# A ring of ten turned tiles, packs in four copies for two thirds of the heads, SyncE's transfers as slots, constants first, a new order table

## The chip, the cores and the metric

The kernel runs on the eight cores of one Trainium2 chip. Sixteen graphs are shared out, two to a core, and no core speaks to another. The time is the device time of the slowest core, in microseconds (us). The engines are named as in the profile: PE is TensorE (PEld its weight loads), DVE is VectorE, ACT is ScalarE, POOL is GpSimd, SP is SyncE, which only issues transfers; "ACTq" and "SPq" are the DMA-issuing instructions of those engines.

## The reference

Each graph has 512 nodes of 384 features. The reference computes two blocks, each added to x.

```
h = relu(layernorm(x));  q, k, v = h @ Wq + bq, h @ Wk + bk, h @ Wv + bv      (12 heads of 32)
scores = q k^T / sqrt(32) + beta * adj, and -9e15 where adj <= 0
x = x + softmax(scores) v
h = relu(layernorm(x));  for each of two layers:
    a = softmax(h h^T / sqrt(384)) * adj, its rows divided by their sums
    ctx = upper(a) (h Wl + bl) + diag(a) (h Ws + bs) + lower(a) (h Wr + br)
    h = relu(layernorm(ctx) * gain + bias)
x = x + h
```

## The kernel before

One core's two graphs are called graph 0 and graph 1. Nodes go in 4 tiles of 128. A product that needs float32 accuracy is made of three float16 products: each operand is split into a high half and the rest, and high x high, high x rest and rest x high are summed (`split_product`, L439).

Attention is cut into 48 units for each graph: 3 thirds of 4 heads, 4 node tiles, 4 heads. A unit is one 128 x 512 tile of scores. VectorE adds the mask and takes the row maximum (`mask_scores`, L706, into the ring `sp` of five tiles), ScalarE takes the exponential (L591), PE turns the tile by four 128 x 128 transposes (`turn_probs`, L445), ScalarE or VectorE copies it out of PSUM into the ring `pt` of six turned tiles (`take_probs`, L603 or L718), and after four units a value step "pv" (L482) multiplies them with v, four heads in four column strips of the array. "ot" (L488) turns the result back, VectorE divides by the row sums (L826) and GpSimd adds it to x (L995). Scores of graph 0 are made from Q and K as they lie, 32 rows a head (`group_scores`, L537). For graph 1, Q and K are written to DRAM and read back by SyncE so that three copies of 32 rows lie under one another (high, high, rest against high, rest, high) and one product of 96 rows gives a tile (`scores`, L550).

The work of every engine is a list in program order. `SLOTS` holds for each piece of work (its kind, graph and number) a slot, a number on a scale on which unit n of both graphs (0 to 95) has slot n; `put` fills it, `LAGS` shifts a kind on one engine, and each engine walks through the slots and does what stands in its list (`ORDER`). The kinds: "la" and "lb" are the two halves of a layer norm, with the inverse root on GpSimd between them (L925, L928); "h1" and "xt" turn a normalised tile; "qk" and "v" are the projections; "wm", "wr" and "wv" split weights; "co" converts the constants beta and the biases; "mk" makes a mask tile; "u", "ex", "en" and "wt" are the second block's scores, exponential, division and turn; "pr" its projections; "cx" its product; "fo" the final sum. An engine never leaves its order: an instruction whose semaphore is late holds up all that stand behind it. Five sets say who does what: `VECTOR_TAKES` (turned tiles copied by VectorE, else ScalarE), `VECTOR_HIGH` (mixing weights rounded by VectorE, else ScalarE), `POOL_MASKS`, `POOL_BLOCKS` and `POOL_SUMS` (masks, triangular blocks and final sums on GpSimd), `ACT_DIVIDES`.

At the start PE runs 12 products that warm it up (L566), and one more before each of the later "h1" pieces. SyncE requests x tiles 0 and 2, the first thirds of WQ and WK, the first mask tile, WV, the rest of WQ and WK, and then its remaining transfers in a fixed order; ScalarE requests x tiles 1 and 3, then the biases (`col_t`) and `beta_t`; GpSimd requests the six weights of the second block (`load_weight`, L952) between its own operations. The "co" step, which waits for both constants, stands first in ScalarE's list, before "h1". V's weight is split by GpSimd in three steps (L933, L935, L937). WQ and WK are staged in `pt`.

## Time and profile before

| | us |
|---|---|
| three runs | 308.35, 309.01, 309.84; median 309.01 |
| the profiled execution, device time | 308.84 |
| its span, slowest core (core 1) | 307.1 |
| spans of the eight cores | 303.6 to 307.1 |
| busy in the span: PE, PEld | 286.4 (93%), 189.2 (62%) |
| busy: DVE, ACT, POOL | 251.4 (82%), 178.1 (58%), 144.7 (47%) |

The device time is 1.7 us above the span, which runs from the first to the last instruction of the core. A busy share is an average over the whole span. Matmuls overlap, so the start of one and the start of the next tell what one takes; the duration of one in a row is that from its start to its last result. "Idle before" stands in brackets behind an instruction, with what ended it.

### The profile page before, as it was taken

How to read it: one execution, taken by the hardware profiler on the slowest of the kernel's cores; microseconds unless marked ns; L12 is line 12 of the kernel's file. 1: busy time of each engine (PE TensorE's matmuls, PEld its weight loads, DVE VectorE, ACT ScalarE, POOL GpSimd, SP SyncE). 2: the span in 40 equal slices, each digit the busy share in tenths (PEclk: the TensorE clock that was granted, in tenths of full speed). 3: DMA queues.
4: the chain of work that ended last, by engine and by line, in shares of the span. 5: the costliest groups of instructions: out<-in, count | busy, mean ns of one | idle time of the engine just before them, and what ended most of it. 6: DMA issues, size and time to landing. Idle time of an engine off the chain costs nothing.

```text
span 307.1 us, 7224 instructions; the slowest of 8 cores (303.6 to 307.1 us)
## 1 busy us (share of the span) xinstructions
PE 286.4 (93%) x2566; PEld 189.2 (62%) x2566; DVE 251.4 (82%) x693; ACT 178.1 (58%) x428; POOL 144.7 (47%) x194
## 2 busy tenths in 40 slices
PE   6499999999999999999999999999999989999980
PEld 2364666656666776767667767776664655665650
DVE  3668899988996895998788968989885798859796
ACT  1335889978898765477547637766633271216400
POOL 4499868624586462132402230337485025521681
PEclk9989999999999999999999999999999999999997
DMA  6995102367465100000000000030011000000002
GB/s 155 290 335 172 61 0 80 113 167 222 91 229 156 51 3 0 2 3 1 2 0 2 0 2 1 3 137 2 29 40 40 0 0 2 1 2 0 3 19 83
DMA packets 11395, 19.21 MB, mean 63 GB/s; under 512 B 1248, under 2 KB 7648, under 8 KB 11232
## 3 DMA queue, kind: packets, MB, share of 16 engines
q1 hardware_dynamic: 9920, 14.81, 15.6%
q0 software_dynamic: 864, 3.54, 4.0%
q10 hardware_dynamic: 576, 0.40, 0.6%
q8 instruction: 21, 0.34, 0.5%
q14 instruction: 14, 0.11, 0.1%
HBM read 15.60 MB, written 3.15 MB: 61 GB/s over the span
## 4 chain that ended last, share of the span: by engine, by line
PE 77%; DVE 12%; POOL 3%; DMA 3%; issue 2%; ACT 1%; ACTq 0%; POOLq 0%; DVEq 0%
PE ps L439 28%; PE ps L445 20%; PE ps L522 9%; PE ps L482 8%; PE ps L495 6%; PE ps L550 3%; PE ps L537 3%; DMA beta_t<-in_beta 3%; DVE u_sb L847 1%; DVE sp L706 1%; POOL wd L415 1%; POOL h L982 1%; DVE xn L766 1%; DVE u_sb L836 1%; PE ps L488 1%
## 5 line engine op out<-in xcount | busy, mean ns | idle before, releaser
L439 PE MATMUL ps<-w,ht 128*128 128x384 f16 x432 | 75.9, 326 | 0.1
L591 ACT ACTIVATE sp<-sp,neg_max 128x512 f32<-128x512 f32 x96 | 69.1, 722 | 6.4 <-DVE neg_max L706 6.2
L706 DVE CUSTOM_DVE_ANT_0 sp<-ps,maskb 128x512 f32<-128x512 f32 x96 | 64.2, 684 | 9.0 <-PE ps L550 6.8
L445 PE MATMUL ps<-ident,sp 128*128 128x128 f32 x384 | 58.0, 277 | 1.1 <-issue 0.5
L439 PEld LDWEIGHTS ps<-w,ht 128*128 128x128 f16 x432 | 42.0, 98 | 25.9 <-issue 0.5
L603 ACT ACTIVATE pt<-ps 128x512 f32<-128x512 f32 x77 | 45.7, 595 | 18.3 <-PE ps L445 16.6
L982 POOL TENSOR_TENSOR h<-hf,h 128x384 f16<-128x384 f32 x32 | 29.5, 930 | 55.7 <-ACT h L662 55.7
L445 PEld LDWEIGHTS ps<-ident,sp 128*128 128x128 f32 x384 | 44.1, 141 | 14.5 <-issue 7.7
L995 POOL TENSOR_TENSOR x_res<-x_res,o_n 128x128 f32<-128x128 f32 x24 | 11.0, 462 | 38.0 <-DVE o_n L826 37.8
L662 ACT ACTIVATE h<-hf 128x384 f16<-128x384 f32 x32 | 16.5, 520 | 18.6 <-DVE hf L875 18.6
L522 PE MATMUL ps<-h,wt 128*128 128x384 f16 x144 | 26.7, 326 | 0.0
L439 PE MATMUL ps<-h_t,w 128*128 128x512 f16 (+1 forms) x135 | 26.6, 357 | 0.0
L482 PE MATMUL ps<-pt,v_nat 128*32 128x128 f32 x768 | 25.9, 276 | 0.3 <-issue 0.3
L482 PEld LDWEIGHTS ps<-pt,v_nat 128*32 128x32 f32 x768 | 19.5, 109 | 6.8 <-issue 5.3
L928 POOL TENSOR_TENSOR ln_rs<-ln_ve,minus_half 128x1 f32<-128x1 f32 x32 | 20.7, 647 | 2.7
L925 POOL TENSOR_SCALAR ln_ve<-ln_mv 128x1 f32<-128x1 f32 x32 | 7.8, 243 | 30.1 <-DVE ln_mv L749 28.9
L495 PE MATMUL ps<-ht 128*128 128x512 f16 (+3 forms) x144 | 21.4, 299 | 0.0
L624 ACT ACTIVATE u_sb<-u_sb,u_neg 128x512 f32<-128x512 f32 x16 | 11.4, 713 | 17.1 <-PE ps L445 17.1
L836 DVE TENSOR_SCALAR_CACHE_REDUCE u_sb<-ps 128x512 f32<-128x512 f32 x16 | 11.0, 690 | 11.8 <-PE ps L495 6.5
L639 ACT ACTIVATE ht<-ps 128x384 f16<-128x384 f32 x16 | 7.7, 487 | 21.9 <-PE ps L445 21.9
L522 PEld LDWEIGHTS ps<-h,wt 128*128 128x128 f16 x144 | 14.0, 98 | 8.9
L875 DVE SCALAR_TENSOR_TENSOR hf<-ps,row_t 128x384 f32<-128x384 f32 x32 | 17.3, 549 | 2.5 <-PE ps L439 2.5
(95 smaller groups left out, 505.0 us busy)
## 6 DMA issues: line engine op xcount, KB each, us to landing
maskb<-in_adj SPq DMA_DIRECT2D x8, 256.0 KB, 8.4
adj_mix<-in_adj SPq DMA_DIRECT2D x2, 1024.0 KB, 6.4
row_t<-in_rows SPq DMA_DIRECT2D x1, 1920.0 KB, 18.3
adj_mix<-in_weights POOLq DMA_DIRECT2D x3, 576.0 KB, 5.8
u_sb<-in_weights POOLq DMA_DIRECT2D x3, 576.0 KB, 4.6
out<-x_res SPq DMA_DIRECT2D x8, 192.0 KB, 1.9
q_pack<-heads SPq DMA_DIRECT2D x9, 128.0 KB, 3.0
k_pack<-heads SPq DMA_DIRECT2D x9, 128.0 KB, 3.1
```

The lines of the kernel that those rows point to most:

```text
L439: last = nc.tensor.matmul(dst, left(c, a), right(c, b), start=(n == 0), stop=(n == len(terms) - 1))
L445: last = nc.tensor.transpose(dst[:, nodes(j)], src(j), ident[:, :])
L482: last = nc.tensor.matmul(dst[HD * g:HD * g + HD, 0:P], v_nat[:, c, P * m + HD * g:P * m + HD * g + HD], pt[:, (G * k + g) % PT_RING, node ...
L495: last = nc.tensor.matmul(dst[:, P * t:N], ht[:, a, c, nodes(t)], ht[:, bb, c, P * t:N], start=(c == 0 and a == bb), stop=(c == C - 1 and ...
L522: last = nc.tensor.matmul(dst[:, 0:D], lhs, h16[:, side, bb, c, :], start=(n == 0), stop=(n == 3 * len(terms) - 1))
L591: nc.scalar.activation(sp[:, r, :], sp[:, r, :], ACT.Exp, bias=neg_max[:, n:n + 1], scale=-1.0, accum_out=z_att[:, n:n + 1]).then_inc(expe ...
L603: nc.scalar.activation(pt[:, n % PT_RING, :], ps[:, TURN_BANKS[n % 2], :], ACT.Copy).then_inc(pt_ready[0], 1)
L662: nc.scalar.activation(h16[:, mat, 0, t, :], hf[:, mat, :], ACT.Copy).then_inc(pr_hi, 1)
L706: nc.vector.tensor_tensor_reduce(sp[:, r, :], ps[:, bank, :], maskb[:, t, :], -SCORE_SCALE, BIG, ALU.add, ALU.min, neg_max[:, n:n + 1]).th ...
L875: nc.vector.scalar_tensor_tensor(out=hf[:, mat, :] if mat < 2 else hs[:, t, :], in0=src[:, 0:D], scalar=1.0 / W_SCALE, in1=row_t[:, b_mix( ...
L928: nc.gpsimd.tensor_tensor(ln_rs[:, norm, t:t + 1], ve, minus_half[:, :], ALU.pow).then_inc(ln_inv[norm], 1)
L982: nc.gpsimd.tensor_tensor(h16[:, mat, 1, t, :], hf[:, mat, :], h16[:, mat, 0, t, :], ALU.subtract).then_inc(pr_lo, 1)
```

## The change

Rings: `pt` has ten tiles (an exponential tile now stands at its number over both graphs, modulo ten), `sp` six. The packs hold two thirds of the heads at a time instead of three, in four copies (high, high, rest, rest against high, rest, high, rest: the product has 128 rows and also sums rest x rest); the last third is written over the first, after the first third's 16 scores of graph 1.

Constants first: ScalarE requests `col_t` and `beta_t` first, then x tile 3 and the first third of WK; SyncE requests x tiles 0 to 2 and the first third of WQ. "co" moves from slot -108.8 to -30.2, behind the third "h1" on ScalarE.

SyncE's later transfers are slots of the table as well: "x1" (x of graph 1), "rw" (the biases and gains of the second block), "wl" (the six weights, until now on GpSimd), "sl" (Q or K of graph 1 to DRAM), "pk" (read back in copies; until now one step with "sl"), "ad" (adjacency for the second block) and "mm" (mask tiles of graph 1). Their order is: x1, wl 3, wl 4, wl 5, sl 0, wl 6, wl 7, mm 0, pk 0, mm 1, sl 1, mm 2, pk 1, sl 2, sl 3, rw, wl 8, sl 4, mm 3, pk 2, ad 0, pk 3, pk 4, sl 5, pk 5, ad 1.

The order table is written anew, with new lags and new sets. Of the sets: `VECTOR_TAKES` has 10 and 3 tiles instead of 13 and 6, `VECTOR_HIGH` 3 weights instead of 5, `POOL_BLOCKS` 5 instead of 9, `POOL_MASKS` 6 instead of 7, `POOL_SUMS` 5 instead of 4, `ACT_DIVIDES` 6 instead of 7. PE's number of instructions is the same. From the table, the rows that the prediction speaks of, and the rest of the diff:


```diff
--- before.py
+++ after.py
@@ -34,8 +34,9 @@
 STEPS = UNITS // G
 LAYERS = 2
 MATS = 3
-PT_RING = 6
-SP_RING = 5
+PT_RING = 10
+SP_RING = 6
+PACK_RING = 2
 
 W_SCALE = 16.0
 SCORE_SCALE = 1.0 / (sqrt(HD) * W_SCALE * W_SCALE)
@@ -43,7 +44,7 @@
 TEMPER = 1.0 / sqrt(D)
 LN_EPS, CTX_EPS, SUM_EPS = 1e-5, 1e-12, 1e-10
 BIG = 3.0e38
-COPIES = 3
+COPIES = 4
 PACK = 16 * COPIES
 
 WQ, WK, WV = 0, 1, 2
@@ -99,52 +100,61 @@
         SLOTS[kind, b, first + k] = slot
 
 
-put("co", 0, -108.8)
...
-put("wm", 0, -50.2, -29.4)
-put("wm", 0, 9.8, 16, 19.4, 26, 33, 37.7, first=3)
...
-put("qk", 0, -16.5, -11.8, 3.1, 5.4, 8, 11.8)
-put("wv", 0, -64.3)
-put("mk", 0, -58.4, -37.4, -0.8, 5)
-put("v", 0, -8.9, -5.4, -5.4, 1.1)
-put("wl", 0, -108.9, -1.3, 10.7, 17.4, 21.9, 27, first=3)
...
-put("mk", 1, 42.1, 47.2, 49.8, 55)
...
-put("pv", 0, 7.1, 10.5, 14.3, 19.4, 22.9, 27.2, 31.7, 36.2, 39.3, 42, 47, 49.3)
-put("ot", 0, 8.8, 12.9, 22.6, 25.2, 28.8, 33.1, 37.1, 40.8, 41.7, 45.5, 50.4, 50.5)
...
-put("pv", 1, 54.2, 58.1, 63.4, 68.4, 71.2, 75, 79.3, 82.1, 87.7, 91.1, 94.5, 106)
-put("ot", 1, 58.8, 59.7, 67.4, 75.2, 77, 78.4, 80.9, 85.6, 89, 93.9, 97.1, 110)
...
+put("co", 0, -30.2)
...
+put("wm", 0, -64.8, -38.4)
+put("wm", 0, 6.7, 21.6, 25, 33.8, 34.6, 54.5, first=3)
...
+put("qk", 0, -26.2, -24.2, -12.2, 4.2, 8.5, 12.2)
+put("wv", 0, -102.2)
+put("mk", 0, -100.6, -96.7, -91.9, -61.1)
+put("v", 0, -19.7, -16.5, -0.3, -0.1)
+put("x1", 0, -399.9)
+put("wl", 0, -129.6, -106.7, -100.4, -67.7, -64.7, 38.1, first=3)
+put("rw", 0, 32.9)
+put("sl", 1, -79.7, -35.2, 1.3, 24.3, 39.9, 169.3)
+put("pk", 1, -48.7, -8.4, 74.8, 95.3, 161.6, 180.2)
+put("ad", 0, 75.6)
+put("ad", 1, 240.7)
+put("mm", 1, -62.8, -46.3, -13.1, 71.1)
...
+put("mk", 1, 30.9, 49.5, 49.8, 57.6)
...
+put("pv", 0, 7.3, 10.2, 15.4, 18.8, 27.2, 31.6, 34.8, 38.6, 44.2, 44.3, 46.7, 50.8)
+put("ot", 0, 11.4, 18.9, 20.9, 27.5, 29, 35.8, 38.9, 40.7, 45.7, 46.4, 47.7, 54.2)
...
+put("pv", 1, 54.2, 59.7, 66.5, 66.5, 74.2, 74.3, 81.3, 87.2, 87.3, 92.6, 97.1, 107.2)
+put("ot", 1, 64.5, 68.4, 70.7, 74, 76.4, 80.1, 87.7, 88.4, 88.5, 95.2, 101.6, 108.3)
...
 
 
 LAGS = {
-    "act": {"h1": -0.3, "qk": 1.1, "pv": 1.3, "xt": 0.3, "pr": 1.9, "wt": 0.3, "wm": -5.2, "ex": -0.1},
-    "dve": {"h1": 0.8, "qk": 1.3, "v": 0, "pv": -2.4, "ot": 0.3,
-            "xt": 0.3, "u": 0.4, "pr": 0.4, "wt": 0.3, "cx": 0.5, "ex": 0.7},
-    "pool": {"ot": 0, "pr": 1.2, "wt": 1.2, "wm": 0},
+    "act": {"h1": 0.5, "qk": 1.1, "pv": 1, "xt": 0.4, "pr": 1.7, "wt": 0.8, "wm": 1.6, "ex": 1.1},
+    "dve": {"h1": 0.8, "qk": 1.3, "v": 1.4, "pv": 4.2, "ot": 0.1,
+            "xt": 0.3, "u": -0.1, "pr": 0.1, "wt": -0.4, "cx": 0.2, "ex": 1.3},
+    "pool": {"ot": -0.5, "pr": 0.9, "wt": 0.8, "wm": 1.5},
 }
 
 
@@ -185,7 +195,7 @@
 
 def arrange():
     global ORDER, BANKS, SLOT_RANGE
-    ORDER = {engine: in_slots(engine) for engine in ("pe", "act", "dve", "pool")}
+    ORDER = {engine: in_slots(engine) for engine in ("pe", "act", "dve", "pool", "sp")}
     every = [n for order in ORDER.values() for n, _ in order]
     SLOT_RANGE = range(min(every), max(max(every), B * UNITS + 1) + 1)
     BANKS = place_banks()
@@ -194,19 +204,19 @@
 arrange()
 
 
-VECTOR_TAKES = [{0, 9, 13, 15, 17, 20, 22, 25, 28, 32, 35, 39, 41}, {7, 10, 20, 28, 31, 39}]
-
-
-
-ACT_DIVIDES = {(1, 0), (1, 1), (1, 2), (1, 3), (1, 4), (1, 5), (1, 6)}
-
-POOL_BLOCKS = {(0, 1), (0, 5), (0, 6), (0, 7), (1, 2), (1, 3), (1, 4), (1, 6), (1, 7)}
-
-POOL_MASKS = {(0, 0), (0, 1), (0, 2), (0, 3), (1, 0), (1, 2), (1, 3)}
-
-POOL_SUMS = {(0, 0), (0, 1), (0, 2), (1, 0)}
-
-VECTOR_HIGH = {(0, 0), (0, 2), (0, 3), (0, 4), (0, 5)}
+VECTOR_TAKES = [{7, 13, 15, 19, 23, 26, 31, 35, 39, 44}, {7, 33, 38}]
+
+
+
+ACT_DIVIDES = {(1, 0), (1, 1), (1, 2), (1, 4), (1, 5), (1, 6)}
+
+POOL_BLOCKS = {(0, 4), (0, 7), (1, 2), (1, 4), (1, 7)}
+
+POOL_MASKS = {(0, 0), (0, 1), (0, 2), (0, 3), (1, 0), (1, 2)}
+
+POOL_SUMS = {(0, 0), (0, 1), (0, 2), (0, 3), (1, 0)}
+
+VECTOR_HIGH = {(0, 1), (0, 2), (0, 3)}
 
 
 def pieces_to(per, b, k):
@@ -241,8 +251,8 @@
             return ctx.enter_context(nc.semaphore(name))
 
         w16 = sb("w16", [P, 3 + MATS * LAYERS, C, 2, D], F16)
-        q_pack = sb("q_pack", [COPIES * HD, H, N], F16)
-        k_pack = sb("k_pack", [COPIES * HD, H, N], F16)
+        q_pack = sb("q_pack", [COPIES * HD, PACK_RING * G, N], F16)
+        k_pack = sb("k_pack", [COPIES * HD, PACK_RING * G, N], F16)
         qk_split = sb("qk_split", [P, 2, 2, N], F16)
         v_nat = sb("v_nat", [P, T, D])
         h1_t = sb("h1_t", [P, 2, C, N], F16)
@@ -481,7 +491,7 @@
                         for g in range(G):
                             last = nc.tensor.matmul(dst[HD * g:HD * g + HD, 0:P],
                                                     v_nat[:, c, P * m + HD * g:P * m + HD * g + HD],
-                                                    pt[:, (G * k + g) % PT_RING, nodes(c)], start=(c == 0),
+                                                    pt[:, (UNITS * b + G * k + g) % PT_RING, nodes(c)], start=(c == 0),
                                                     stop=(c == T - 1), tile_position=(0, HD * g))
                 elif kind == "ot":
                     pe.wait_ge(emptied["pv"], STEPS * b + k + 1)
@@ -546,7 +556,7 @@
                     for w in range(2):
                         wait_packed(pe, 1, w, m)
                 pe.wait_ge(masked, UNITS + n - len(SCORE_BANKS) + 1)
-                h = G * m + g
+                h = G * (m % PACK_RING) + g
                 nc.tensor.matmul(ps[:, SCORE_BANKS[n % len(SCORE_BANKS)], :], q_pack[:, h, nodes(t)], k_pack[:, h, :],
                                  start=True, stop=True).then_inc(scored, 1)
 
@@ -600,7 +610,7 @@
                 if UNITS * i + n >= PT_RING:
 
                     act.wait_ge(filled["pv"], STEPS * i + (n - PT_RING) // G + 1)
-                nc.scalar.activation(pt[:, n % PT_RING, :], ps[:, TURN_BANKS[n % 2], :], ACT.Copy).then_inc(
+                nc.scalar.activation(pt[:, (UNITS * i + n) % PT_RING, :], ps[:, TURN_BANKS[n % 2], :], ACT.Copy).then_inc(
                     pt_ready[0], 1)
 
             def step(kind, b, k):
@@ -677,10 +687,11 @@
                 nc.scalar.activation(w16[:, j, :, 0, of], staged(j)[:, :, of], ACT.Copy, scale=W_SCALE).then_inc(
                     mix_hi[0] if j in MIX_WEIGHTS else w_hi[j], 1)
 
-            for t in range(1, T, 2):
-                nc.scalar.dma_start(x_res[:, 0, t, :], by_tile(x, 0)[:, t, :]).then_inc(x_loaded[t], 16)
             nc.scalar.dma_start(col_t[:, :, :], cols).then_inc(const_dma, 16)
             nc.scalar.dma_start(beta_t[:, 0:1], beta).then_inc(const_dma, 16)
+            nc.scalar.dma_start(x_res[:, 0, T - 1, :], by_tile(x, 0)[:, T - 1, :]).then_inc(x_loaded[T - 1], 16)
+            nc.scalar.dma_start(staged(WK)[:, :, FIRST], weight_source(WK)[:, :, FIRST]).then_inc(
+                w_loaded[stage_of(WK)], 16)
             for n in SLOT_RANGE:
                 if 0 <= n + EXP_AHEAD < B * UNITS:
                     exps(*divmod(n + EXP_AHEAD, UNITS))
@@ -715,7 +726,7 @@
                     wait_staging_read(dve)
                 if UNITS * i + n >= PT_RING:
                     dve.wait_ge(filled["pv"], STEPS * i + (n - PT_RING) // G + 1)
-                nc.vector.tensor_copy(pt[:, n % PT_RING, :], ps[:, TURN_BANKS[n % 2], :]).then_inc(pt_ready[1], 1)
+                nc.vector.tensor_copy(pt[:, (UNITS * i + n) % PT_RING, :], ps[:, TURN_BANKS[n % 2], :]).then_inc(pt_ready[1], 1)
 
             def make_mask(b, t):
                 dve.wait_ge(consts, NCONST)
@@ -945,12 +956,6 @@
                 nc.gpsimd.tensor_tensor(w16[:, j, :, 1, :], staged(j), w16[:, j, :, 0, :],
                                         ALU.subtract).then_inc(mix_lo, 1)
 
-            def load_weight(j):
-                if j > WV + 1:
-
-                    pool.wait_ge(*((w_lo[WV], 1) if j == WV + 2 else (mix_lo, j - MIX_WEIGHTS[0] - 1)))
-                nc.gpsimd.dma_start(staged(j), weight_source(j)).then_inc(w_loaded[stage_of(j)], 16)
-
             def make_mask(b, t):
                 due = sum(w in POOL_MASKS for w in pieces_to(T, b, t))
                 pool.wait_ge(consts, NCONST)
@@ -966,9 +971,7 @@
                 nc.gpsimd.tensor_tensor(maskb[:, t, :], maskb[:, t, :], mask_t, ALU.add).then_inc(mask_ready[1], 1)
 
             def step(kind, b, k):
-                if kind == "wl":
-                    load_weight(k)
-                elif kind == "wm" and k in MIX_WEIGHTS:
+                if kind == "wm" and k in MIX_WEIGHTS:
                     mix_weight_lo(k)
                 elif kind == "mk" and (b, k) in POOL_MASKS:
                     make_mask(b, k)
@@ -1014,16 +1017,28 @@
 
         @block.sync
         def _(sp_q):
+            def load_weight(j):
+                if j > WV + 1:
+
+                    sp_q.wait_ge(*((w_lo[WV], 1) if j == WV + 2 else (mix_lo, j - MIX_WEIGHTS[0] - 1)))
+                sp_q.dma_start(staged(j), weight_source(j)).then_inc(w_loaded[stage_of(j)], 16)
+
+            def spill(b, k):
+                sp_q.wait_ge(emptied["qk"], PER["qk"] * b + k + 1)
+                sp_q.dma_start(heads[b, k], split_of(b, k)).then_inc(spilled[b][k % 2][k // 2], 16)
+
             def pack(b, k):
 
 
                 w, m = k % 2, k // 2
-                sp_q.wait_ge(emptied["qk"], PER["qk"] * b + k + 1)
-                sp_q.dma_start(heads[b, k], split_of(b, k)).then_inc(spilled[b][w][m], 16)
                 sp_q.wait_ge(spilled[b][w][m], 16)
+                if m >= PACK_RING:
+
+                    sp_q.wait_ge(scored, UNITS + G * T * (m - PACK_RING + 1))
+                to = G * (m % PACK_RING)
                 dst = q_pack if w == 0 else k_pack
-                for r, half in enumerate((0, 0, 1) if w == 0 else (0, 1, 0)):
-                    sp_q.dma_start(dst[HD * r:HD * r + HD, G * m:G * m + G, :],
+                for r, half in enumerate((0, 0, 1, 1) if w == 0 else (0, 1, 0, 1)):
+                    sp_q.dma_start(dst[HD * r:HD * r + HD, to:to + G, :],
                                    heads[b, k, :, half, :].rearrange("(g e) n -> e g n", g=G)).then_inc(
                                        packed[b][w][m], 16)
 
@@ -1044,10 +1059,9 @@
                 wait_both(sp_q, fin, POOL_SUMS, T, b, t)
                 sp_q.dma_start(by_tile(out, b)[:, t, :], x_res[:, b, t, :]).then_inc(stored, 16)
 
-            for t in range(0, T, 2):
+            for t in range(T - 1):
                 sp_q.dma_start(x_res[:, 0, t, :], by_tile(x, 0)[:, t, :]).then_inc(x_loaded[t], 16)
-            for j in (WQ, WK):
-                sp_q.dma_start(staged(j)[:, :, FIRST], weight_source(j)[:, :, FIRST]).then_inc(w_loaded[stage_of(j)], 16)
+            sp_q.dma_start(staged(WQ)[:, :, FIRST], weight_source(WQ)[:, :, FIRST]).then_inc(w_loaded[stage_of(WQ)], 16)
             load_mask(0, 0)
             sp_q.dma_start(staged(WV), weight_source(WV)).then_inc(wv_loaded, 16)
             for j in (WQ, WK):
@@ -1055,18 +1069,26 @@
             sp_q.dma_start(row_t[:, BV, :], rows[:, BV, :]).then_inc(bv_loaded, 16)
             for t in range(1, T):
                 load_mask(0, t)
-            sp_q.dma_start(x_res[:, 1, :, :], by_tile(x, 1)).then_inc(x1_loaded, 16)
-            sp_q.dma_start(row_t[:, BV + 1:, :], rows[:, BV + 1:, :]).then_inc(rows_loaded, 16)
-            pack(1, 0)
-            pack(1, 1)
-            pack(1, 2)
-            pack(1, 3)
-            load_adj(0)
-            for t in range(T):
-                load_mask(1, t)
-            pack(1, 4)
-            pack(1, 5)
-            load_adj(1)
+            def step(kind, b, k):
+                if kind == "x1":
+                    sp_q.dma_start(x_res[:, 1, :, :], by_tile(x, 1)).then_inc(x1_loaded, 16)
+                elif kind == "rw":
+                    sp_q.dma_start(row_t[:, BV + 1:, :], rows[:, BV + 1:, :]).then_inc(rows_loaded, 16)
+                elif kind == "wl":
+                    load_weight(k)
+                elif kind == "sl":
+                    spill(b, k)
+                elif kind == "pk":
+                    pack(b, k)
+                elif kind == "ad":
+                    load_adj(b)
+                elif kind == "mm":
+                    load_mask(b, k)
+
+            for n in SLOT_RANGE:
+                for late in range(2):
+                    for s in ORDER["sp"].get((n, bool(late)), ()):
+                        step(*s)
             for b in range(B):
                 for t in range(T):
                     store(b, t)
```

## Rows read from the trace of the kernel before

**Rows 1.** Stages: length, busy PE, PEld, DVE, ACT, POOL; clock, DMA share, GB/s

```profile
0.00:15.00 15.00, 8.06 (x36) 4.08 (x37) 7.35 (x17) 4.15 (x9) 6.97 (x20) 0.96 0.81 222
15.00:25.00 10.00, 9.84 (x78) 6.18 (x76) 6.13 (x9) 2.84 (x4) 9.39 (x7) 0.89 1.00 327
25.00:97.00 72.00, 70.10 (x810) 44.83 (x806) 66.03 (x173) 63.41 (x159) 48.27 (x49) 1.00 0.41 120
97.00:214.00 117.00, 116.92 (x1074) 82.24 (x1073) 98.06 (x295) 75.09 (x188) 39.81 (x61) 1.00 0.06 19
214.00:250.00 36.00, 33.82 (x275) 22.15 (x274) 28.40 (x83) 16.56 (x37) 17.12 (x25) 1.00 0.07 23
295.00:307.10 12.10, 3.65 (x23) 1.96 (x21) 9.05 (x19) 0.52 (x1) 4.96 (x8) 0.87 0.18 65
```

**Rows 2.** Spans of the cores, the fastest

```profile
core 0: 303.6 us, clock 0.991
```

**Rows 3.** Slowest core in order of time: start, us, engine, line, [idle before, releaser]

```profile
10.93 0.21 ACT L616 ACTIVATE col<-col_t 128x6 f32<-128x6 f32 x1 [6.94 <-DMA beta_t<-in_beta]
...
12.25 0.39 PE L566 MATMUL ps<-tri 128*128 128x512 f16 x1 [3.75 <-DVE h_t L797]
...
13.98 1.15 POOL L933 TENSOR_SCALAR u_sb<-u_sb 128x1152 f32<-128x1152 f32 x1 [3.63 <-DMA u_sb<-in_weights]
...
16.63 2.37 POOL L937 TENSOR_TENSOR w<-u_sb,w 128x1152 f16<-128x1152 f32 x1
...
19.57 1.63 PE L439 MATMUL ps<-w,h_t 128*128 128x384 f16 x9
...
24.39 0.83 PE L537 MATMUL ps<-qk_split 32*128 32x512 f16 x12
...
27.95 0.83 PE L537 MATMUL ps<-qk_split 32*128 32x512 f16 x12 [0.33 <-DVE neg_max L706]
```

**Rows 4.** The same places on core 0, TensorE

```profile
16.68 4.55 PE L439 MATMUL ps<-w,h_t 128*128 128x384 f16 x27 [0.46 <-POOL w L937]
...
21.16 0.83 PE L537 MATMUL ps<-qk_split 32*128 32x512 f16 x12
```

**Rows 5.** TensorE around a value step, slowest core

```profile
59.51 0.27 PE L488 MATMUL ps<-ident,o_t 128*128 128x128 f32 x1
59.71 1.08 PE L482 MATMUL ps<-pt,v_nat 128*32 128x128 f32 x32
60.72 1.09 PE L445 MATMUL ps<-ident,sp 128*128 128x128 f32 x8
61.65 0.59 PE L439 MATMUL ps<-h_t,w 128*128 128x512 f16 x2
```

**Rows 6.** Durations by line: count | busy us, mean ns | idle before

```profile
L718 DVE COPY pt<-ps 128x512 f32<-128x512 f32 x19 | 13.0, 684 | 0.2 <-PE ps L445 0.2
...
L603 ACT ACTIVATE pt<-ps 128x512 f32<-128x512 f32 x77 | 45.7, 595 | 18.3 <-PE ps L445 16.6 <-PE ps L482 1.2
...
L952 POOL DMA_DIRECT2D adj_mix<-in_weights x3 | 2.7, 903 | 0.6 <-POOL w L945 0.6
...
L787 DVE TENSOR_SCALAR w<-adj_mix 128x1152 f16<-128x1152 f32 x3 | 4.0, 1345 | 0.0
```

**Rows 7.** The hand-over to the second graph, slowest core

```profile
67.78 1.25 SPq L1026 DMA_DIRECT2D k_pack<-heads  x3
...
85.84 0.68 DVE L706 CUSTOM_DVE_ANT_0 sp<-ps,maskb 128x512 f32<-128x512 f32 x1
...
92.65 0.38 PE L550 MATMUL ps<-k_pack,q_pack 96*128 96x512 f16 x1
```

**Rows 8.** DMA issues of the page: count, KB each, median us to landing

```profile
k_pack<-heads SPq DMA_DIRECT2D x9, 128.0 KB, 3.1
```

**Rows 9.** TensorE's waits in the last stage, slowest core

```profile
234.11 0.52 PE L445 MATMUL ps<-ident,xn 128*128 128x128 f32 x3 [0.77 <-DVE xn L763]
...
249.90 0.63 PE L445 MATMUL ps<-ident,u_sb 128*128 128x128 f32 x4 [1.00 <-ACT u_sb L631]
```

54 lines of the change are left out of this document (28 added, 26 removed).

## The prediction, made before the changed kernel was timed

> **What bounds the kernel now.** I read the share of busy time by stage first, then the waits in order of time, then durations by line. TensorE (PE) is the bound: from 97 to 214 us it is busy 116.92 of 117 us, from 25 to 97 us 70.10 of 72 [rows 1]. So an edit there pays only if it takes a wait or work from PE. What is left lies at both ends. At the start the slowest core's ScalarE waits 6.94 us for the constant beta, which is queued behind two tiles of x; the evictions of the first turned tiles stand behind it, and PE idles 3.75 us [rows 3]. But PE's path then goes through another wait: GpSimd gets V's weights at 13.98, its last of three steps begins at 16.63 and takes 2.37, and only then, at 19.57, does PE begin the V product; the first scores follow at 24.39 [rows 3]. On core 0 PE reaches that product early and waits 0.46 us for GpSimd (16.68), first scores at 21.16 [rows 4]; its span is 303.6 against 307.1 of core 1 [rows 2]. The 3.2 us between the two starts are nearly the 3.5 between the spans: what starts late ends late, as PE has no slack in between. At the end (214 to 250) PE idles 2.18 us [rows 1], 0.77 and 1.00 of it in two waits [rows 9]; the last 12.1 us belong to VectorE (9.05 busy, PE 3.65) [rows 1].
>
> The profiled execution took 308.84 us for a span of 307.1; the median of the three runs is 309.01, 0.17 above it. I make the sum against 308.84 and add 0.17.
>
> **The change part by part.**
>
> Start, constants first. The beta wait goes and with it PE's 3.75 us. What is late next is V's weight. SyncE's queue holds as many bytes ahead of it as before (a tile of x came, the first third of K's weight, 192 KB, went to ScalarE's queue), and ScalarE's queue as many as before. So V lands as before, and GpSimd ends at 16.63 + 2.37 = 19.00 on core 1; PE followed 0.57 later [rows 3], on core 0 it was waiting [rows 4]. I let it follow in 0.15: -0.4. From V to the scores core 1 needs 4.82, core 0 4.48 [rows 3, 4]: the difference is a wait for an eviction of Q or K, which is now done early, -0.3. The order puts a Q product (9 matmuls of 512 columns) in the place of a V product (9 of 384) there: work brought forward, 0 in sum. Bounds: -3.75 if V is not the bound, +1 if the queues bring V late. Taken: -0.7.
>
> One could hope for more from the second queue. If it ran beside SyncE's, V would stand behind 192 KB less, at the 327 GB/s of 15 to 25 us [rows 1] 0.6 us sooner. The Trainium skill, DMA: Bandwidth & Descriptors, section Issuing engines are not separate DMA queues, says that transfers of all issuing engines run on the same 16 DMA engines and interleave, so that a second issuer saves issue time alone; by it the gain is 0. The row sides with it: beta, 4 bytes a partition, was on ScalarE's own queue and still ended ScalarE's wait only at 10.93 [rows 3]. I take 0.
>
> After the first scores PE waits 0.33 us for VectorE's mask operations before the second group (27.95) [rows 3]. Two V products now stand between the groups where one stood, 1.6 us more of work (as the one at 19.57): -0.3 (bounds 0 and -0.4).
>
> Pairs of value products. The new table puts "pv" steps back to back four times (8 and 9; 2 and 3, 4 and 5, 7 and 8 of the second graph). In the trace a turn by itself takes (61.65 - 60.72)/8 = 0.116 us; the one ahead of a pv lasts 59.71 - 59.51 = 0.20, and the pv, eight rounds of four strips, 1.01 against 8 x 0.116 = 0.93 [rows 5]. So going into and out of the four-strip form costs about 0.16 to 0.2, and a pair saves one of each: 4 x 0.16 = -0.65 (bounds 0 and -0.8).
>
> Packs. The fourth copy adds 6 transfers to SyncE (1.25/3 = 0.42 us of issue each [rows 7]) and makes the product 128 rows deep instead of 96; its columns stay 512, so PE takes 0 (bounds -0.2 and +0.2, as 48 of them run). The two-slot ring adds a wait to SyncE before the last thirds (16 scores of graph 1 issued); behind it stand one spill, one pack and the last adjacency load, all needed a third of a graph later: 0, cover some 40 us of PE's work.
>
> SyncE's slots. Six weight loads leave GpSimd (0.90 us each, 5.4) [rows 6]; GpSimd is busy 48.27 of 72 us [rows 1], so that alone buys 0. The new order ties graph 1's mask loads (after units 35, 39, 43, 47 of graph 0) in between spills and packs. The K pack of the first third now stands behind the third mask load: unit 43's mask operation ends at 85.84 + 0.68 = 86.5; one load and four pack issues at 0.42 put the last issue at 88.2, and at 3.1 us to landing [rows 8] it is there at 91.3. PE wants it at 92.65 [rows 7]. Margin 1.3 us on medians; bounds 0 and +3.5 (a landing twice as long ends at 94.4, the mask tile's 256 KB ahead add 0.8, and PE may come 1 us earlier). Taken: +0.2. GpSimd's first mask of graph 1 moves ahead to slot 30 and waits for unit 35 and the load; behind it queue the sums of heads and two weight splits. VectorE needs the second of those sums only at slot 45, so I take 0. The rows' 1.9 MB go from the start to slot 32, 20 slots before their use: 0.
>
> Rings and shares. Ten turned tiles and six score tiles let ScalarE and VectorE run further ahead. In 25 to 97 us VectorE loses 3 turned tiles (0.684) and 2 weight roundings (1.345), -4.7; ScalarE gets 3 tiles (0.595) and one rounding (at most 1.345), +3.1 [rows 6]. VectorE goes from 66.0 to 61.3 of 72, ScalarE from 63.4 to 66.5 [rows 1]: the fuller of the two stays at 92%. PE's idle time there is 1.90, less the 0.3 counted above; I take a third of the rest, -0.5 (bounds -1.4, and +3.4 as in the rival below). Later VectorE also gets four mask blocks, eight operations on half a tile each, at most 8 x 0.684, and loses 3 tiles, 2.05 [rows 6]; it has 19 us spare of 117 there [rows 1]: 0 (bounds -0.5 and +0.5). The other moves between the engines (one mask, one division, one final sum) are one operation each: 0, with the same cover.
>
> End. Graph 1's value step 10 now stands behind the last turn of the exponentials and its output turn behind two products of the mixing, so that nothing waits there, and GpSimd takes the root for the last tile ahead of two subtractions, so that the 0.77 wait for that tile goes [rows 9]: -0.77 and 0.4 of the remaining idle of 214 to 250 [rows 1]; the last output turn right behind its own value step makes PE wait for a copy by ScalarE, which I estimate at 0.45 (a lone turn takes 0.27 from start to end [rows 5], the copy is of its size). -0.7 (bounds -1.5 and +0.5). The 1.00 wait for a division stays: its chain on VectorE is unchanged. The tail has the same operations in another order: 0 (bounds -0.5 and +0.5).
>
> Sum: -0.7 - 0.3 - 0.65 + 0.2 - 0.5 - 0.7 = -2.65; 308.84 - 2.65 + 0.17 = 306.4.
>
> **The rivals.**
>
> (1) V's weights land sooner or were not the bound: the whole 3.75 goes instead of 0.7, -3.05 more: 303.3. Against it: core 0's wait for GpSimd.
>
> (2) The half clock moves. On core 1 PE's 3.75 idle us [rows 3] were followed by a lower clock: 0.96 of full over the first 15 us and 0.89 over the next 10 [rows 1], so for a part of them the lower level, 1.2 GHz, and the V product was reached late for it. With Q and K done early PE now waits before V, and a fall of clock there would slow V, Q and the scores, which are on the path. The rows give 10 x 0.11 = 1.1 us lost in 15 to 25 and 15 x 0.04 = 0.6 before: +1.7 on the forecast, 308.1. The Trainium skill, TensorE: Matmul & The Clock Gate, section The HAM clock gate, says that a throttled clock is the default and activity lifts it; by it the new wait would be such a lapse. Core 0, which waited at that place for 0.46 us [rows 4], made the scores in 4.48 us, faster than core 1, so the chance is small.
>
> (3) SyncE hands over late: the K pack costs its bound of 3.5: 306.4 + 3.3 = 309.7, no change. It decides where the landing exceeds 4.4 us after the last issue.
>
> (4) The other side: ScalarE becomes the bound in the first graph. It was busy 88% with PE saturated; if the 12% idle are needed for its in-order waits, 66.5 us of work take 66.5/0.88 = 75.6 us, +3.5, and the gain of 0.5 is lost: 306.4 + 4.0 = 310.4, slower than before. For it: each exponential stands ahead of evictions that PE waits for. Against it: VectorE ran the same stage at 92%. It decides where ScalarE is over about 92% busy and PE's idle time in the stage is over 4 us.
>
> **How the numbers follow.** Forecast 0.52 (own range 305.0 to 307.5), rival 1 0.08, rival 2 0.10, rival 3 0.15, rival 4 0.15. Predicted 306.4; the range 303.3 to 310.4 runs from rival 1 to rival 4 and leaves out 2 in 10. Measurement tells 0.5%, 1.55 us, from no change: faster is under 307.5 (nearly all of the forecast, rival 1, and a little of 2, some 0.58), slower is over 310.6 (half of rival 4, some of 3, and what none of them names: 0.15), the rest 0.27.
>
> **What would show it.** Beta's wait on ScalarE is gone and PE's first V product starts within 0.2 us of GpSimd's last step; first scores still near 4.5 to 4.9 us after it. Adjacent value steps lie 0.2 us closer. PE idle in 25 to 97 under 1.5 us, in 214 to 250 near 1.4. The first product on the packed tiles follows its predecessor without a wait. The forecast is wrong if the first scores do not come earlier, if PE idles over 3 us in the first graph, or if the K pack is what ends its wait.

## The result, and the profile after

Beside the kernel before on one chip the changed kernel took 307.76 us (median) against 308.54, a ratio of 0.9955 (95% interval 0.9937 to 0.9973); in a second comparison 308.30 against 309.43, 0.9964 (0.9940 to 0.9989). Ratios and means leave out the executions in which cores ran in a slower state, so that a ratio isn't that of the two medians. So it is 1.1 to 1.4 us faster by the ratios, 0.8 and 1.1 by the medians, where 2.65 were forecast. The profiled execution took 305.44 us with a span of 303.5 (core 5). It is the quickest of all twenty, so that spans below are also given as means over the runs of a comparison.

The stages of the changed kernel's slowest core, in the columns of [rows 1]:

```profile
0.00:15.00 15.00, 9.78 (x66) 5.33 (x67) 7.34 (x18) 4.57 (x10) 6.81 (x20) 1.00 0.80 219
15.00:25.00 10.00, 8.39 (x54) 3.97 (x53) 6.90 (x8) 3.33 (x5) 9.46 (x6) 1.00 0.79 251
25.00:97.00 72.00, 70.03 (x814) 45.87 (x813) 61.91 (x171) 66.69 (x166) 41.26 (x45) 1.00 0.34 91
97.00:214.00 117.00, 116.95 (x1084) 83.58 (x1082) 102.35 (x301) 79.35 (x195) 40.31 (x54) 1.00 0.18 52
214.00:250.00 36.00, 33.52 (x271) 21.54 (x270) 28.54 (x86) 15.21 (x33) 17.43 (x24) 1.00 0.05 18
295.00:303.50 8.50, 0.51 (x4) 0.10 (x1) 6.02 (x12) 0.00 (x0) 3.70 (x5) 0.79 0.26 93
```

TensorE still bounds it: 116.95 of 117 us. From 25 to 97 us it idles 1.97 us, hardly better than the 1.90 of before; from 214 to 250 it idles 2.48, where 1.4 were expected and 2.18 stood before.

The start of the same core in order of time answers [rows 3]:

```profile
9.24 0.55 PE L455 MATMUL ps<-ident,xn 128*128 128x128 f32 x3 [1.36 <-DVE xn L774]
...
11.40 0.20 ACT L626 ACTIVATE col<-col_t 128x6 f32<-128x6 f32 x1
...
13.29 1.15 POOL L944 TENSOR_SCALAR u_sb<-u_sb 128x1152 f32<-128x1152 f32 x1 [3.15 <-DMA u_sb<-in_weights]
...
15.74 2.36 POOL L948 TENSOR_TENSOR w<-u_sb,w 128x1152 f16<-128x1152 f32 x1
...
18.25 3.09 PE L449 MATMUL ps<-w,h_t 128*128 128x384 f16 x18 [1.61 <-POOL w L948]
...
23.21 0.83 PE L547 MATMUL ps<-qk_split 32*128 32x512 f16 x12
```

Beta's wait is gone: ScalarE converts the constants without one. TensorE now reaches the V product early and waits 1.61 us for GpSimd, and starts 0.15 after it, as the forecast had it.

The hand-over to graph 1 answers [rows 7]: SyncE's requests and TensorE on core 5.

```profile
72.84 0.34 SPq L1049 DMA_DIRECT2D maskb<-in_adj  x1
73.23 1.85 SPq L1041 DMA_DIRECT2D q_pack<-heads  x4
77.70 0.36 SPq L1049 DMA_DIRECT2D maskb<-in_adj  x1
78.10 0.43 SPq L1028 DMA_DIRECT2D heads<-qk_split  x1
83.77 0.33 SPq L1049 DMA_DIRECT2D maskb<-in_adj  x1
84.15 1.84 SPq L1041 DMA_DIRECT2D k_pack<-heads  x4
86.04 0.91 SPq L1028 DMA_DIRECT2D heads<-wt  x2
86.99 0.47 SPq L1076 DMA_DIRECT2D row_t<-in_rows  x1
87.50 0.69 SPq L1024 DMA_DIRECT2D u_sb<-in_weights  x1
...
89.37 0.30 PE L498 MATMUL ps<-ident,o_t 128*128 128x128 f32 x1
90.79 0.38 PE L560 MATMUL ps<-k_pack,q_pack 128*128 128x512 f16 x1 [1.12 <-DMA k_pack<-heads]
```

K's spill (78.10) stands behind the second mask load and its pack (84.15) behind the third, each of which waits for a unit of graph 0. Its last transfer begins at 85.57 and lands 5.1 us later, not 3.1 (the last line of the view of these four; the 3.1 of [rows 8] is counted in the same way, from a transfer's own issue), and TensorE waits for it: 1.12 us here.

```profile
DMA to landing us min/median/max: 3.4/4.3/5.1
```

From the start of graph 0's last mask operation to the first packed product the eight timelines show 1.27, 1.28, 1.47, 1.68, 2.35, 2.56, 2.86 and 2.93 us (in the second comparison up to 4.13), against 1.10 on every core before. By the profile this is the wait that took the place of others.

### The profile page after: what moved, and what is told of

Same layout as the page of the kernel before. It is cut to its first block, busy times and chain, and to the rows that moved or that the text cites. A ratio compares the mean times of both kernels' runs of the same rounds, so it can differ in the third digit from the quotient of the medians.

```text
span 303.5 us, 7229 instructions; the slowest of 8 cores (301.2 to 303.5 us)
## 1 busy us (share of the span) xinstructions
PE 283.3 (93%) x2566; PEld 188.1 (62%) x2566; DVE 251.0 (83%) x695; ACT 183.2 (60%) x436; POOL 136.2 (45%) x178
## 3 DMA queue, kind: packets, MB, share of 16 engines
HBM read 16.39 MB, written 3.15 MB: 64 GB/s over the span
## 4 chain that ended last, share of the span: by engine, by line
PE 69%; DVE 11%; POOL 9%; DMA 5%; issue 3%; SPq 1%; ACT 1%; DVEq 0%; POOLq 0%; ACTq 0%
PE ps L449 24%; PE ps L455 16%; PE ps L532 11%; PE ps L505 6%; PE ps L492 6%; PE ps L560 4%; DMA u_sb<-in_weights 3%; POOL hs L965 3%; DMA k_pack<-heads 2%; POOL maskb L971 2%; PE ps L547 2%; DVE sp L717 1%; POOL maskb L968 1%; DVE ln_st L758 1%; DVE xn L777 1%
## 5 line engine op out<-in xcount | busy, mean ns | idle before, releaser
L455 PE MATMUL ps<-ident,sp 128*128 128x128 f32 x384 | 57.0, 276 | 0.5 <-issue 0.2
L613 ACT ACTIVATE pt<-ps 128x512 f32<-128x512 f32 x83 | 49.3, 596 | 11.1 <-PE ps L455 10.4
L985 POOL TENSOR_TENSOR h<-hf,h 128x384 f16<-128x384 f32 x32 | 31.0, 979 | 55.2 <-ACT h L672 55.2
L998 POOL TENSOR_TENSOR x_res<-x_res,o_n 128x128 f32<-128x128 f32 x24 | 11.7, 492 | 55.9 <-DVE o_n L837 55.9
L449 PE MATMUL ps<-h_t,w 128*128 128x512 f16 (+1 forms) x135 | 25.2, 336 | 0.4 <-DVE h_t L808 0.4
L492 PE MATMUL ps<-pt,v_nat 128*32 128x128 f32 x768 | 25.1, 275 | 0.4 <-DVE pt L729 0.4
L560 PE MATMUL ps<-k_pack,q_pack 128*128 128x512 f16 x48 | 18.2, 380 | 1.1 <-DMA k_pack<-heads 1.1
L601 ACT ACTIVATION_READ_ACCUMULATOR sp<-sp,neg_max 128x1 f32 x96 | 19.3, 201 | 0.0
## 6 DMA issues: line engine op xcount, KB each, us to landing
row_t<-in_rows SPq DMA_DIRECT2D x1, 1920.0 KB, 12.2
```

The costliest lines, as they stand in the source:

```text
L449: last = nc.tensor.matmul(dst, left(c, a), right(c, b), start=(n == 0), stop=(n == len(terms) - 1))
L455: last = nc.tensor.transpose(dst[:, nodes(j)], src(j), ident[:, :])
L492: last = nc.tensor.matmul(dst[HD * g:HD * g + HD, 0:P], v_nat[:, c, P * m + HD * g:P * m + HD * g + HD], pt[:, (UNITS * b + G * k + g) % P ...
L560: nc.tensor.matmul(ps[:, SCORE_BANKS[n % len(SCORE_BANKS)], :], q_pack[:, h, nodes(t)], k_pack[:, h, :], start=True, stop=True).then_inc(s ...
L601: nc.scalar.activation(sp[:, r, :], sp[:, r, :], ACT.Exp, bias=neg_max[:, n:n + 1], scale=-1.0, accum_out=z_att[:, n:n + 1]).then_inc(expe ...
L613: nc.scalar.activation(pt[:, (UNITS * i + n) % PT_RING, :], ps[:, TURN_BANKS[n % 2], :], ACT.Copy).then_inc(pt_ready[0], 1)
```

## The experiments

Beside each ratio stands the mean span over all cores and runs, and the mean of the slowest core, in us. "Half-clock share" is the share of core executions with a mean granted clock under 0.9885; in the traces these are cores with a stretch at 1.2 GHz instead of 2.4 near the start, and in e3, e4 and e5 also cores that fell to it behind the wait for the K pack.

| kernel | ratio to the kernel before (95%) | mean core | slowest core |
|---|---|---|---|
| kernel before, beside e1 to e4 | | 305.60 | 307.52 |
| e1, kernel before again | 1.0006 (0.9986 to 1.0026) | 305.41 | 307.37 |
| e2, packs ahead of the masks | 0.9964 (0.9942 to 0.9986) | 304.25 | 306.19 |
| e3, fillers at the start | 1.0023 (1.0001 to 1.0046) | 304.96 | 307.90 |
| e4, V's weight first | 0.9963 (0.9938 to 0.9987) | 303.87 | 306.32 |
| kernel before, beside e5 to e8 | | 305.49 | 307.55 |
| e5, changed kernel again | 0.9964 (0.9940 to 0.9989) | 304.25 | 306.31 |
| e6, K's spill ahead | 0.9870 (0.9835 to 0.9904) | 302.44 | 303.62 |
| e7, e6 with V first and fillers | 0.9886 (0.9853 to 0.9919) | 302.38 | 304.08 |
| e8, kernel before with constants first | 0.9990 (0.9968 to 1.0012) | 305.78 | 307.38 |
| kernel before, beside e9 to e12 | | 305.45 | 307.47 |
| e9, e6 again | 0.9860 (0.9829 to 0.9891) | 302.45 | 303.45 |
| e10, e9 with the pairs undone | 0.9972 (0.9950 to 0.9993) | 305.14 | 306.45 |
| e11, e9 with a later last turn | 0.9897 (0.9867 to 0.9928) | 303.41 | 304.40 |
| e12, e9 with shorter rings | 1.0010 (0.9987 to 1.0033) | 306.42 | 307.80 |

Theory A: the gain that is missing is lost to the K pack. Theory B: it is lost to the half clock at the start (the second rival of the prediction).

### e1 and e5: both kernels again

> The kernel before once more, for the span and clock of every core in every run. In the changed kernel 42% of 144 core executions had a mean clock under 0.9885, with a mean span of 304.5 us against 302.9 of the others. If the half clock at the start is what ate the gain (theory B), the kernel before has clearly fewer such cores, under 30%, and a mean core span near 305.0, so that the cores' mean fell by more than the slowest core's. If it is the K pack and the end stage (theory A), the share is the same, near 40%, and mean and slowest core moved alike by 1.2 to 1.6 us.

> The changed kernel once more beside runs of the kernel before on the same chip, for the spans of all cores. Ratio 0.9955; mean core span 1.3 to 2.0 us under that of the kernel before. Theory A (K pack late): from the last mask of graph 0 to the first packed product between 1.3 and 3 us, differing by core, against 1.1 on every core of the kernel before. Theory B (more half clock at the start): the share of core executions with a mean clock under 0.9885 is clearly above the 0.38 of the kernel before.

The half-clock share was 0.38 in the kernel before (0.35 in e1, 0.35 beside e5) and 0.49 in the changed one (0.42 in the first comparison): a little more, if anything. But a core that had it took 306.74 against 304.89 us before, 1.85 longer (1.96 beside e5), and in the changed kernel 304.80 against 303.72, 1.08 longer (in the first comparison 304.49 against 302.98, 1.51). So the half clock became cheaper. Mean and slowest core both fell by 1.24, so it isn't the slowest cores alone that lose. B does not explain it.

### e2: packs ahead of the masks

```diff
-put("mm", 1, -62.8, -46.3, -13.1, 71.1)
+put("mm", 1, -8.3, -8.2, -8.1, 71.1)
```

> The changed kernel with the packs of the first third requested before the mask tiles of graph 1. Theory A (the K pack comes late on most cores: from the last mask of graph 0 to the first packed product 1.28 us on the two quickest cores, 1.5 to 2.9 on the others): that time is 1.3 us or less on every core, the mean core span falls from 303.6 to about 302.8, ratio to the kernel before about 0.993. Theory B (only the clock matters): no change, 0.9955.

The wait for the pack went: 1.27 to 1.32 us on all eight cores. The time stayed. SyncE, GpSimd and VectorE of the slowest core show why:

```profile
68.26 0.43 SPq L1028 DMA_DIRECT2D heads<-qk_split  x1
75.15 1.72 SPq L1041 DMA_DIRECT2D k_pack<-heads  x4
76.91 10.40 SPq L1049 DMA_DIRECT2D maskb<-in_adj  x3
...
81.49 1.93 POOL L965 TENSOR_SCALAR hs<-maskb 128x512 f32<-128x512 f32 x1 [11.77 <-issue]
...
93.88 0.29 DVE L837 TENSOR_TENSOR o_n<-ps,rz_att 128x128 f32<-128x128 f32 x1 [2.62 <-POOL x_res L998]
```

SyncE now waits 6.4 us for K's spill to land before it may request the pack, and the first mask goes out at 76.91 instead of 72.84. GpSimd, which makes that mask in the middle of its list, stands idle for 11.77 us (7.43 on core 5 of the changed kernel); behind it queue two weight splits and the sums of heads, and VectorE waits 2.62 us for one of those. Between the first and the last packed product TensorE now idles 1.16 us in the mean of the cores, 0.05 in the changed kernel. The wait was passed on to a longer queue. This alone didn't settle A.

### e6 and e9: K's spill ahead of the masks, its pack behind the first

The spill of K needs only the evicted product, which is there before 67 us (below, SyncE issues it without a wait). It goes ahead of the first mask load, so that SyncE needn't wait for it afterwards; the pack goes right behind Q's.

```diff
-put("sl", 1, -79.7, -35.2, 1.3, 24.3, 39.9, 169.3)
-put("pk", 1, -48.7, -8.4, 74.8, 95.3, 161.6, 180.2)
+put("sl", 1, -79.7, -63, 1.3, 24.3, 39.9, 169.3)
+put("pk", 1, -48.7, -48.6, 74.8, 95.3, 161.6, 180.2)
```

> The changed kernel with K's spill ahead of the first mask load of graph 1 and K's pack right behind Q's; the mask loads keep their times. Theory A (the K pack is late because its spill and it stand behind waits for units 40 and 44, and moving it ahead with its spill only passed the wait on to the masks): K pack issued near 77, packed product 1.3 us behind the last mask of graph 0 on every core, the first mask of graph 1 as soon as in the changed kernel; core mean 0.8 us lower than in the changed kernel, ratio 0.993. Rival C (the transfers of that stretch are slow wherever they stand, as the spill took 6.4 us to land when moved ahead with the masks behind it): a mask or a pack is late again, ratio 0.9955 or above.

> The version with K's spill ahead once more, as the base of the next three. Theory A: ratio 0.987 again, mean core span 3 us under the kernel before, 1.3 us from the last mask of graph 0 to the first packed product on every core. If the five runs of it so far were lucky (theory C): nearer 0.993.

The slowest core of e6, SyncE and TensorE:

```profile
66.91 0.48 SPq L1028 DMA_DIRECT2D heads<-qk_split  x1
74.28 0.34 SPq L1049 DMA_DIRECT2D maskb<-in_adj  x1
74.66 1.86 SPq L1041 DMA_DIRECT2D q_pack<-heads  x4
76.56 2.24 SPq L1041 DMA_DIRECT2D k_pack<-heads  x4
79.13 6.43 SPq L1049 DMA_DIRECT2D maskb<-in_adj  x2
...
90.95 0.38 PE L560 MATMUL ps<-k_pack,q_pack 128*128 128x512 f16 x1
```

The pack is issued 7.6 us sooner, no mask moves, and the product follows without a wait: 1.27 or 1.28 us behind the last mask on all eight cores, in both runs. The mean core fell by 1.81 us against e5 and the slowest by 2.69, more than the 0.8 expected. (The wait itself is 1.21 us in the mean of e5's profiled cores.) A holds, and two moved entries make a kernel that beats both: 305.60 and 305.03 us, ratios 0.987 and 0.986.

The four transfers don't land faster in e6. This is their view on its core 5, to be set beside the one above:

```profile
DMA to landing us min/median/max: 4.0/4.1/4.9
```

Over the eight cores the last of the four takes 3.7 to 5.5 us from its issue to its landing in the changed kernel, 3.6 to 6.7 in e5 and 4.0 to 6.0 in e6; in the kernel before the last of three took 2.5 to 3.4. What the edit gives is time: in the changed kernel the last transfer is requested 3.35 us before the last mask operation ends, and the product can follow that by 0.59, so 3.9 us cover a landing of 4.6 (mean); in e6 it is requested 12.2 us before, and the pack has landed 6 to 8 us before that mask operation ends, on every core.

What makes the landing long is not settled. The DMA columns (last two) of the stretch in which the transfers are under way, first in the changed kernel's core 5, then in e6's:

```profile
87.00:91.00 4.00, 2.88 (x66) 2.44 (x59) 2.31 (x9) 3.79 (x11) 2.52 (x4) 1.00 1.07 280
```

```profile
78.00:84.00 6.00, 6.00 (x73) 3.87 (x72) 4.50 (x13) 6.00 (x15) 5.44 (x5) 1.00 0.77 175
```

In the changed kernel the pack shares the engines with the spills, the rows (1.9 MB) and a weight that SyncE requests within 3 us behind it, and they are full (1.07). That the rows, though requested later on the same queue, slow it is one reading; no run moves the rows alone, and e6 speaks against it as the only cause: there Q's pack stands right ahead and a mask load behind, the engines are not full (0.77), and the pack takes as long.

### e3, e4 and e7: an earlier start

e3, more fillers in TensorE's waits; e4, V's weight ahead of the first mask tile:

```diff
+                if (kind, b) == ("h1", 0) and k:
+                    warm((0, 6, 4, 3)[k])
+                elif (kind, b, k) == ("qk", 0, 0):
+                    warm(2)
                 dst = take_bank(kind, b, k)
...
-                    if (kind, b) == ("h1", 0) and k:
-                        warm(WARM_BETWEEN)
```

```diff
-            load_mask(0, 0)
             sp_q.dma_start(staged(WV), weight_source(WV)).then_inc(wv_loaded, 16)
+            load_mask(0, 0)
```

> The changed kernel with more filler products (6, 4, 3 and 2 instead of 1, 1, 1 and 0) in TensorE's waits of the start, the result of none of which is used. Theory B: no half clock near 12 us on any core, the mean core span falls by 0.7 (42% of 1.7 us) and the slowest core's by 1.5, ratio about 0.9905. Theory A: the half clock goes but GpSimd's split of V's weight covers most of it; the traces show 0.2 to 0.9 us on the path of the four cores that had it, so the mean falls 0.25 and the slowest core's 0.5, ratio about 0.994.

> The changed kernel with V's weight requested ahead of the first mask tile. If V's weight bounds the start, as forecast, it lands 256 KB at about 327 GB/s, 0.8 us, sooner, TensorE's first V product and the first scores come 0.8 us sooner on every core and the ratio is about 0.993. Rival: the bytes of all queues are shared out so that the order on one queue changes little: V's landing and the ratio stay (0.9955). A third: V is sooner but something behind it (masks, Q and K) is then late: first product of V sooner, first scores not.

Neither of e3's expectations held; e4's ratio stayed, as its rival said. The fillers did what they should at the start: no core of the profile fell to the half clock there. But from the last mask to the packed product 1.5 to 3.7 us passed, and core 6 shows what follows:

```profile
92.43 0.38 PE L562 MATMUL ps<-k_pack,q_pack 128*128 128x512 f16 x1 [2.21 <-DMA k_pack<-heads]
```

and, of the same core, the next 4.6 us in the columns of [rows 1]:

```profile
92.40:97.00 4.60, 4.57 (x46) 3.53 (x47) 3.77 (x13) 1.98 (x5) 1.74 (x5) 0.63 0.93 247
```

TensorE waits 2.21 us for the pack and then runs 4.6 us at a mean granted clock of 0.63, most of it at 1.2 GHz, with work queued. Over the runs of e3 a quarter of the core executions had a low mean clock and took 307.15 us against 304.19. In e4 V landed at 12.3 us in the mean of the cores (12.7 and 13.2 in the changed kernel), but the first scores came at 22.92 (22.97 and 23.45 there; in e3 23.55), so the start gained little or nothing, and the time from mask to packed product rose to 2.8 to 4.6 us on seven cores. Why the hand-over takes longer in both than in the changed kernel is open.

e7 has both edits (5, 3 and 2 fillers) on top of e6:

> As the run before, and V's weight requested ahead of the first mask tile, and fillers of 5, 3 and 2 products instead of 1, 1 and 1 at the start. Theory A: with the K pack out of the way what the start gains stays: another 0.8 us from V and 0.3 from the half clock, ratio 0.989 to 0.990, few cores with a half clock before 20 us. Rival C: the earlier start makes a transfer near 90 us late by as much, ratio 0.993 or above.

With the pack out of the way the fillers took the half-clock share to 0.05, and no core waited for the pack. Yet the mean core is that of e6, 302.38 against 302.44. So the two edits together are worth less than 0.1 us in the mean of the cores once the pack is in time (the slowest core is 0.46 longer); our 1.1 us for the two was wrong. TensorE waits for GpSimd at the V product either way; whether one edit gains what the other costs was not taken apart.

### e8: constants first, by itself

The kernel before with the changed one's requests at the start and "co" at slot -31.

```diff
-put("co", 0, -108.8)
+put("co", 0, -31)
...
-            for t in range(1, T, 2):
-                nc.scalar.dma_start(x_res[:, 0, t, :], by_tile(x, 0)[:, t, :]).then_inc(x_loaded[t], 16)
             nc.scalar.dma_start(col_t[:, :, :], cols).then_inc(const_dma, 16)
             nc.scalar.dma_start(beta_t[:, 0:1], beta).then_inc(const_dma, 16)
+            nc.scalar.dma_start(x_res[:, 0, T - 1, :], by_tile(x, 0)[:, T - 1, :]).then_inc(x_loaded[T - 1], 16)
+            nc.scalar.dma_start(staged(WK)[:, :, FIRST], weight_source(WK)[:, :, FIRST]).then_inc(
+                w_loaded[stage_of(WK)], 16)
...
-            for t in range(0, T, 2):
+            for t in range(T - 1):
...
-            for j in (WQ, WK):
-                sp_q.dma_start(staged(j)[:, :, FIRST], weight_source(j)[:, :, FIRST]).then_inc(w_loaded[stage_of(j)], 16)
+            sp_q.dma_start(staged(WQ)[:, :, FIRST], weight_source(WQ)[:, :, FIRST]).then_inc(w_loaded[stage_of(WQ)], 16)
```

> The kernel before with the start of the changed one: constants requested first, x tiles and the first thirds shared out as there, the step that converts the constants behind the third turned tile on ScalarE. By the forecast's step (V's weight is late next): beta's wait is gone, TensorE's first V product follows GpSimd's split by 0.15, -0.7 us, ratio 0.9977. Rival 1 (V is not the bound): 2 us or more, ratio 0.993 or below. A third possibility: nothing is won where a core's start is bound by V already, so that only the slowest core gains.

By itself it is worth nothing that can be told: 0.999. Rival 1 falls. The first scores came at 22.3 to 23.8 us on the eight cores, where they came at 21.2 to 24.4 (in e1 21.1 to 25.5) before: in this one execution the late cores gain and the early ones don't; the mean is 22.74 against 22.44 and 23.10. And five cores then lost more at the hand-over, as core 7 shows:

```profile
89.94 1.93 POOL L961 TENSOR_SCALAR hs<-maskb 128x512 f32<-128x512 f32 x1 [2.46 <-issue]
...
94.05 0.69 DVE L707 CUSTOM_DVE_ANT_0 sp<-ps,maskb 128x512 f32<-128x512 f32 x1 [2.41 <-POOL maskb L967]
```

The first mask tile of graph 1, requested behind 1 MB of adjacency, took 10 us to land (7.1 to 9.9 on the eight cores, 5.8 to 8.2 in the two profiles before), and VectorE waited 2.41 us for its mask. In the profile of the kernel before three cores show such a wait (0.2, 0.4 and 1.4 us), in e1 none. Why it grew here is open.

### e10: the pairs undone

```diff
-put("pv", 0, 7.3, 10.2, 15.4, 18.8, 27.2, 31.6, 34.8, 38.6, 44.2, 44.3, 46.7, 50.8)
+put("pv", 0, 7.3, 10.2, 15.4, 18.8, 27.2, 31.6, 34.8, 38.6, 44.2, 45.1, 46.7, 50.8)
...
-put("pv", 1, 54.2, 59.7, 66.5, 66.5, 74.2, 74.3, 81.3, 87.2, 87.3, 92.6, 97.1, 107.2)
+put("pv", 1, 54.2, 59.7, 66.45, 67.1, 74.2, 75.05, 81.3, 87.2, 88.1, 92.6, 97.1, 107.2)
```

> The version with K's spill ahead, the four adjacent pairs of value steps taken apart again by a turn or a product between the two. By the forecast's step each pair saves one way into and one out of the four-strip form: mean core span 0.65 us higher than in the base (0.16 for each pair), ratio 0.989. Rival: the pairs only shift a wait (the second step of a pair then waits for its turned tiles), no difference, 0.987.

TensorE around the first pair, in e9 and then in e10 (both core 1); the lines answer [rows 5]:

```profile
87.03 1.96 PE L492 MATMUL ps<-pt,v_nat 128*32 128x128 f32 x64
88.92 1.09 PE L455 MATMUL ps<-ident,sp 128*128 128x128 f32 x8
89.85 0.30 PE L498 MATMUL ps<-ident,o_t 128*128 128x128 f32 x1
```

```profile
86.21 1.08 PE L492 MATMUL ps<-pt,v_nat 128*32 128x128 f32 x32
87.22 0.66 PE L455 MATMUL ps<-ident,sp 128*128 128x128 f32 x4
87.81 1.08 PE L492 MATMUL ps<-pt,v_nat 128*32 128x128 f32 x32
88.82 0.66 PE L455 MATMUL ps<-ident,sp 128*128 128x128 f32 x4
89.31 0.27 PE L498 MATMUL ps<-ident,o_t 128*128 128x128 f32 x1
...
90.39 0.30 PE L498 MATMUL ps<-ident,o_t 128*128 128x128 f32 x1 [0.58 <-ACT o_t L667]
```

From the first value step to the first output turn 2.82 us pass with the pair and 3.10 without. Summed over the four, from start to start of TensorE's matmuls and with the waits taken out, the pairs save 0.93 us. Another 1.4 of the 2.7 are idle time that the edit itself makes (mean of the cores): an output turn stands close behind each second step and waits for ScalarE's copy, 1.8 us in three waits on core 1 where e9 has 0.5 in one. Some 0.4 are left over. So the way in and out is real and dearer than 0.65, and e10's total is no measure of it.

The Trainium skill, TensorEngine Tiling (Array Packing), section Key Properties, says that a change of tiling mode drains TensorE. The trace agrees: 0.23 us for each way in and out that is saved.

### e11: the last output turn later

```diff
-put("ot", 1, 64.5, 68.4, 70.7, 74, 76.4, 80.1, 87.7, 88.4, 88.5, 95.2, 101.6, 108.3)
+put("ot", 1, 64.5, 68.4, 70.7, 74, 76.4, 80.1, 87.7, 88.4, 88.5, 95.2, 101.6, 114.1)
```

> The version with K's spill ahead, the last output turn of graph 1 one mixing product later, so that ScalarE's copy lies beside that product. By the forecast's step the turn's wait, estimated at 0.45 and 0.457 us in the trace, goes: mean core span 0.45 lower, ratio 0.9855. Rival: the turn feeds the norm of the last tile, whose turned tile PE wants next; that wait grows by as much as was won, no difference.

The rival was right, and more: 0.96 us slower in the mean. The last stage of the changed kernel (core 5), then of e11 (core 1):

```profile
220.57 0.52 PE L455 MATMUL ps<-ident,xn 128*128 128x128 f32 x3 [0.36 <-DVE xn L774]
...
224.06 0.30 PE L498 MATMUL ps<-ident,o_t 128*128 128x128 f32 x1 [0.49 <-ACT o_t L667]
...
227.47 0.52 PE L455 MATMUL ps<-ident,xn 128*128 128x128 f32 x3 [0.19 <-DVE xn L774]
...
246.76 0.63 PE L455 MATMUL ps<-ident,u_sb 128*128 128x128 f32 x4 [1.00 <-ACT u_sb L641]
```

```profile
226.64 0.52 PE L455 MATMUL ps<-ident,xn 128*128 128x128 f32 x3 [0.38 <-DVE xn L774]
...
229.79 1.46 PE L449 MATMUL ps<-w,ht 128*128 128x384 f16 x8 [1.17 <-DVE ht L808]
```

The 0.49 us for the copy go, as sized; but the turn feeds VectorE's division, the sum, the norm and the turned tile behind it, and TensorE then waits 1.17 us for that.

### e12: shorter rings

```diff
-PT_RING = 10
-SP_RING = 6
+PT_RING = 9
+SP_RING = 5
```

> The version with K's spill ahead, nine turned tiles instead of ten and five score tiles instead of six (with eight turned tiles the order table can't run). By the forecast's step the longer rings are worth 0.5 us in the first graph, through VectorE and ScalarE running ahead: a shorter one loses at most that, ratio 0.987 to 0.989. Rival: the new order leans on the rings, and stalls at each value step cost 2 us or more, ratio above 0.993.

The rival was right: 4.0 us in the mean of the cores, more than the whole gain of 3.0. The first graph's stage in e9 and e12 (both core 1):

```profile
25.00:97.00 72.00, 71.14 (x822) 46.59 (x821) 62.94 (x174) 66.59 (x166) 41.74 (x45) 1.00 0.34 95
```

```profile
25.00:97.00 72.00, 68.66 (x800) 44.30 (x798) 59.89 (x163) 64.68 (x161) 40.13 (x42) 1.00 0.36 92
```

TensorE idles 3.34 us there instead of 0.86, and no engine is fuller. What the trace shows waiting for a free tile is ScalarE: its copies into the turned tiles wait 2.7 us for value steps, which free them, where they waited 0.4 in e9 (core 1, up to 90 us). The order table is made for ten and six tiles and can't spare one of each. Whether the ring of scores has a part in it was not taken apart.

## Why the prediction was right, and where it was not

The time lies in the range and on the side forecast, at a third to a half of the size. The likeliest case's own range, 305.0 to 307.5, just missed the 307.76. It came about otherwise than told: the third rival, priced as a case of its own, came true, and what it left was as large as forecast by luck. Without its +0.2 for the packs the forecast was -2.85, and the mean core of e9 is 3.0 under that of the kernel before; but the 1.4 us for the start and the end didn't come, and 1.4 that nobody had priced did. Of the three signs that were to show it wrong, two are there: in the mean of the cores the first scores don't come earlier, and the K pack ends TensorE's wait.

- **Bound.** Right. TensorE bounds it, and each gain is a wait or a drain taken from it.
- **Start, -0.7.** Mechanism right: V's weight is next, 0.15 behind GpSimd. The sum was read from core 1, a late core; in the mean of the cores the first scores came at 22.44 and 23.10 us before (the profile and e1), at 22.97 and 23.45 after, so some 0.5 later; 0.48 of that is the Q product brought forward (4.96 from V to the scores on core 5 against 4.48 on core 0 before, [rows 4]). So 0. Late cores don't gain either: the latest first scores of a profile are 24.4 and 25.5 before, 23.9 and 25.5 after, 25.7 in e9.
- **Fill, -0.3, and mid stage, -0.5.** Right: with the pack in time TensorE idles 0.71 us from the first scores to the first packed product (mean of the eight cores, e9) against 1.56, so -0.85 for both.
- **Pairs, -0.65.** Mis-sized: 0.93, over the upper bound of 0.8.
- **Packs, +0.2.** This is the step that failed. The issue times were right: the last request begins 1.8 us behind unit 43's mask operation, where 1.7 were computed. The landing was taken as 3.1 us from the median of [rows 8], which came from transfers requested at 68, 79 and 100 us, with the DMA engines busy at 0.45 to 0.57. It took 5.1 on the slowest core of the profile and 6.3 on that of e5, so a margin of 1.3 became a wait. By the runs the term is +1.8 in the mean and +2.7 in the slowest core (e5 against e6), not +0.2. The bounds, 0 to +3.5, held it. Beside it the rows were priced at 0 because their own use is 20 slots off; whether they slow a transfer that is due at once was not asked, and no run shows it.
- **GpSimd's mask at slot 30, priced at 0.** Right in the changed kernel, but e2 shows how little cover it had: with the load 4 us later VectorE waits 2.62.
- **Rings.** The value of the five added tiles, four turned ones and one of scores, was to be a part of 0.5. As the order stands the last one of each carries 4 us (e12), but before and after differ in order and rings at once, so this isn't a term of the sum.
- **End, -0.7.** Wrong: TensorE idles 2.48 us from 214 to 250 instead of 2.18. The 0.77 of [rows 9] went, but 0.36, 0.49 and 0.19 came for turned tiles and the copy (the 0.49 had been estimated at 0.45), and the division's 1.00 stayed as said. The "0.4 of the remaining idle" had no row to stand on. From the last packed product to the last matmul the mean core idles 3.36 us in e9 and 3.22 before, so +0.1.
- **Rivals.** 1 fell with e8. 2 fell: the half clock is nearly as frequent as before and costs 1.1 to 1.5 us instead of 1.85, in e9 0.55 (302.76 against 302.21). 3 came true: it was to decide where the landing exceeds 4.4 us; in the profile it does so on four cores, and these four wait 0.9 to 1.5 us, the others 0.24 at most. 4 fell: ScalarE is busy 66.69 of 72 us, the 66.5 computed, and TensorE idles no longer for it.

With the pack in time the parts sum to -0.93 (pairs), -0.85 (fill and mid stage), about 0 (start) and +0.1 (end), -1.6 in all, of the 3.0. Counted between the same pieces of work, in the means of the eight cores of e9 and of the profile before: from the first scores to the first packed product 66.14 us pass instead of 68.07, from there to the last matmul 204.57 instead of 205.75, from its start to the end of the span 8.35 instead of 8.78. So 0.4 of the other 1.4 lie in the tail, which had been priced at 0, and 0.2 are idle time between packed products. The rest is TensorE's own time, 0.4 on either side of the hand-over, beyond the pairs and the Q product brought forward; what it is stays open.

## What to carry to other kernels

Price a moved transfer by its landing among the requests that will stand beside it in its new place, not by a median from another stretch, or request it so early that a landing of twice the median is covered; and split what it waits for: a spill that is ready early is requested early, so that only the part with a real wait stands behind it. When a queue that issues in order mixes requests with waits, list each request with the time at which its data are ready and the time at which they are needed; here two entries out of that order cost the slowest core twice what the whole change brought. To find where a change gained, count between the same pieces of work, and on all cores: two cores that start 2 us apart put different work into the same window.

## What the runs showed of the hardware that we had not expected

The last transfer of the first K pack, 128 KB, took 3.6 to 6.7 us to land where some 3 MB (two spills, the rows, a weight) were requested in the 3 us behind it (1.07 of the 16 engines' time, 280 GB/s on one core), though it was first in their queue; it took 4.0 to 6.0 in e6, where half a megabyte of Q's pack stood ahead and one mask load behind (0.77, 175 GB/s). The median of the kernel before was 3.1 [rows 8]. The Trainium skill, DMA: Bandwidth & Descriptors, section Issuing engines are not separate DMA queues, says that transfers interleave on the same 16 engines whoever issues them; the trace agrees as far as it goes, here within one queue: with other requests around them the same 128 KB took up to twice the median. Which of the requests does it no run shows.

Seven waits of TensorE at this hand-over, of 1.85 to 3.15 us (two cores of e3, four of e4, core 3 of e5), were followed by some microseconds at the lower clock, 0.66 in the mean of the next 5. After one of 2.70 us (core 2 of e5), and after those of 0.9 to 1.5 us in the changed kernel, the clock stayed at 1.00. The seven cores need 214.25 to 214.39 us from the first packed product to the end, the others of these profiles 212.17 to 213.06. So a late hand-over can cost a second time, here some 1.6 us.
